# Graph layer L2 on Trainium2: reciprocal without Newton step and without GpSimd, whole 128x4096 buffers per instruction

## Chip, cores, metric

The kernel runs on one core of one Trainium2 chip. The metric is device time in microseconds (us) for one execution of the whole program. Engines: TensorE (PE; PEld are its weight loads), VectorE (DVE), ScalarE (ACT), GpSimd (POOL), SyncE (SP, which here only issues DMAs).

## What is computed

Four graph layers L0 to L3 follow one another on x (4096x128, float32) with one 4096x4096 matrix adj; each is `x = layernorm(x + layer(x, adj))`. L0 is a two-step wavelet layer (four products with adj), L1 a two-head attention, L3 a product followed by a maximum over neighbours. The change is in L2 and in the product of L3. Cut to what matters:

```
def L2(z, dist, W, B, mu, sigma):
    h = z @ W + B
    mask = (dist < 0.5) & ~eye
    r = where(mask, dist, 1.0)
    S = where(mask, exp(-(1/r - 1/mu)**2 / (2*sigma**2)), 0.0)
    return S @ h

def L3(x, adj, weight, bias):
    out = max(adj @ (x @ weight) + bias, 0)
    return row-wise maximum of out over the neighbours in adj
```

## The kernel before, in words

**Data.** adjT (the transposed matrix) comes in slices. Four buffers A0 to A3, each 128x4096 float32 (2 MB), hold two 128x2048 tiles each: two blocks of 128 source rows (j, j+1) times one half h of the target columns. A product runs over h = 0, 1 and within each over 32 blocks; so there are 64 tiles, or 32 buffers full. `load_A` (L301) fills a buffer. VS holds copies of the two 128x128 feature blocks that belong to a buffer (`load_V`, L306, a DMA inside the chip). `product` (L654) multiplies: per tile four float32 matmuls of 128x512 (L687; each appears as two passes in the trace, so two records), accumulating over 32 tiles in PSUM banks 0 to 3. The same four banks serve both halves. At the end of a half, ACT copies them to OT (`half_out`, L809, in L2; `evacuate`, L870, elsewhere) before PE starts the next half.

**L2 in the kernel before.** Each 128x2048 tile goes through this chain; U is a ring of eight tiles, T of two:

- `cut` (L1385, DVE): L1391 sets entries of 0.5 or more to zero, L1400 multiplies one 128x128 block by a mask DD (the diagonal block by notid, the others by ones; DD is picked by a register).
- `guess` (L1033, ACT): step 0 (L1039) is Ln(a + tiny), step 1 (L1043) is Exp(-u), a first reciprocal. A table load stands before each run of four Ln and each run of four Exp.
- Newton step: POOL computes T = A * U (L549), DVE `newton` (L1442, L1445) computes U = (T - 2) * U.
- `square`: for tiles 0, 2, 4, 6 of 8 (DVE_SQUARES) on DVE, L1453 (scale and bias) and L1455 (u * u); for the others on ACT (L1064).
- `weight` (L1058, ACT): L1072 is Exp(-u), the finished weights.
- PE multiplies VS by U (`product(..., weights=True)`).

**Order.** All orders are written out by hand and tied by semaphores. DVE's loop is: four cuts of the next group, then four newtons with the two squares of the present one, twice per iteration (L1469 ff.). ACT's loop is `batch` (L1076): four Ln, then four times Exp and weight of the group before. SP issues a new load of a buffer after POOL has read it (t_made, L422 ff.) and then the load of VS when PE has finished with it. The first cuts and Ln are done ahead of L2: DVE makes four cuts at the end of L1, before the loop that finishes L1 (L1411, L1419); ACT makes four Ln after its part of that loop (L1026, L1030) and before its Sqrt for the layer norm (`normalise`, L917, L920).

**L3 in the kernel before** is `product(USES_L3)` in a loop with VS, and `evacuate` with Relu. Meanwhile DVE makes lists of neighbours (L1491 to L1518) from cand2, which SP loads at the start of L3. After that the maximum over neighbours (PE L797, DVE L1573 and L1558, POOL L574) runs; the change does not touch it.

Of the kernel before, what the change touches and what calls it, by code (L numbers as in the profile page):

```python
# [18 lines left out]
DVE_SQUARES = (0, 2, 4, 6)  # L19
# [20 lines left out]
USES_L3 = USES_L2 + 2 * ITERS  # L40
# [4 lines left out]
def program(nc, x, xT, adj, adjT, W1, f1, W2, f2, ff0, ff0T, ff1T, attc, g1, b1, g2, b2,  # L45
            L2W, L2B, mu, sigma, L3W, L3b, out):
    with ExitStack() as ctx:
# [248 lines left out]
        def _(sp):
# [116 lines left out]
            sp.wait_ge(mask_made, L1_LOADS * 4)  # L413
            for b in range(NBUF):
                load_A(b, 2 * b, 0)
            sp.wait_ge(x_ready, 2)
            sp.dma_start(BB, L2B.partition_broadcast(P)).then_inc(l2c_in, 16)
            sp.wait_ge(v_ready, 10)
            for b in range(NBUF):
                load_V(b, 2 * b, V[:, :, :])  # L420
            with sp.Fori(1, 2 * ITERS) as n:
                h = sp.snap(n // ITERS)  # L422
                first = sp.snap((n * 8 + h * 16) % NT, max_val=NT - 8)
                for step in range(NBUF + 2):
                    if step < NBUF:
                        sp.wait_ge(t_made, 8 * n + (2 * step - 6))
                        load_A(step, sp.snap(first + 2 * step, max_val=NT - 2), h)
                    if step >= 2:
                        b = step - 2
                        sp.wait_ge(a_out[b], n + USES_L2)  # L430
                        load_V(b, sp.snap(first + 2 * b, max_val=NT - 2), V[:, :, :])


            for b in range(NBUF):
                sp.wait_ge(a_out[b], USES_L3)
            sp.dma_start(cand2.rearrange("p t n -> p (t n)"), cand_d).then_inc(cand_in, 16)
            product_loads(USES_L3, V[:, :, :], 0, 11, False)
# [35 lines left out]
        def _(pool):  # L473
# [121 lines left out]
        def _(pe):  # L595
# [58 lines left out]
            def product(u0, aofs=0, p=None, weights=False):  # L654
# [15 lines left out]
                with pe.Fori(0, 2) as h:  # L670
                    pe.wait_ge(acc_free, 4 * (u0 // (2 * ITERS)) * 2 + 4 * h)

                    def one(it, first, last):
                        u = pe.snap(h * ITERS + it)
                        for b in range(NBUF):
                            if not weights:
                                pe.wait_ge(a_in[b], 16 * u + 16 * (u0 + 1 + aofs))
                            pe.wait_ge(vs_in[b], 16 * u + 16 * (u0 + 1))
                            for m in range(8):
                                jj, k = m // 4, m % 4  # L680
                                if weights:
                                    if k == 0:
                                        pe.wait_ge(e_made, 8 * u + (2 * b + jj + 1))
# [17 lines left out]
                    if p is not None:  # L701
                        turned_half(h)
# [991 lines left out]
```

## Time and profile before

| | |
|---|---|
| median of 3 runs | 3339.27 us (3337.97 to 3340.48) |
| the profiled execution | 3337.65 us |
| its span in the trace | 3336.1 us |
| L0 (with neighbour search) | about 0 to 1240 us |
| L1 | about 1240 to 1750 us |
| L2, first DVE work on it after its features to last copy out of PSUM | 1762.44 to 2453.61 us |
| product of L3 | 2491.24 to 2717.65 us |
| maximum over neighbours, end | about 2720 to 3336 us |
| busy over the span: PE, DVE, ACT, POOL | 75%, 72%, 30%, 25% |

How to read it: the span is the time from the first to the last instruction of the profiled execution; some 1.6 us lie around it. A share of busy time is a mean over stages with different limits, so it has to be read per stage.

### The profile page before, as it was taken

What the parts mean: (1) busy time and instruction counts of PE and PEld (TensorE: products, weight loads), DVE (VectorE), ACT (ScalarE), POOL (GpSimd) and SP (SyncE); (2) the same over time, 40 slices, a digit from 0 to 9 for tenths busy, and PEclk for the clock granted to TensorE, in tenths of its full rate; (3) what the DMA queues carried; (4) which work ended last, traced back from release to release, by engine and by line L of the source; (5) the groups of instructions that cost most, each with busy time, mean ns of one, the idle gap of its engine ahead of it and who ended that gap; (6) DMA issues with size and microseconds to landing.
All of it is one profiled execution on the core that took longest, in us unless ns stands there. A gap on an engine that the chain in (4) does not pass through costs nothing.

```text
span 3336.1 us, 35504 instructions
## 1 busy us (share of the span) xinstructions
PE 2518.0 (75%) x10725; PEld 1410.2 (42%) x10789; DVE 2389.9 (72%) x3572; ACT 1005.5 (30%) x1176; POOL 839.9 (25%) x706
## 2 busy tenths in 40 slices
PE   7999999999999569999943444444469967667773
PEld 3444444444444369999932111111134433223221
DVE  3665665666566557777689999999977417768776
ACT  1222122122221443333276666666630020000000
POOL 2000000000000000000004555555510016666663
PEclk9999999999999779999976777776679989879897
DMA  7888887888788154444302333322139857776663
GB/s 290 316 298 294 316 297 267 319 297 312 270 299 295 44 224 142 152 163 152 125 3 84 107 107 107 107 95 93 56 134 324 310 167 154 117 103 121 115 103 46
DMA packets 160711, 610.81 MB, mean 183 GB/s; under 512 B 16688, under 2 KB 62160, under 8 KB 111088
## 3 DMA queue, kind: packets, MB, share of 16 engines
q1 hardware_dynamic: 138256, 551.78, 46.2%
q0 software_dynamic: 22368, 57.87, 10.4%
q8 instruction: 54, 0.88, 0.1%
q14 instruction: 33, 0.27, 0.0%
HBM read 538.15 MB, written 39.98 MB: 173 GB/s over the span
## 4 chain that ended last, share of the span: by engine, by line
PE 54%; DVE 20%; issue 12%; DMA 5%; POOL 4%; ACT 3%; POOLq 1%; DVEq 1%; ACTq 0%; SPq 0%
PE PS L687 34%; PE PS L748 14%; DVE A L1391 4%; DVE R L1445 4%; DVE R L1453 3%; POOL R L574 3%; DMA R<-table_d,R 3%; PE PS L797 2%; DVE R L1455 2%; PE PS L648 2%; DVE OT L1573 2%; DVE st L1191 1%; PE PS L640 1%; POOLq L582 1%; ACT X L924 1%
## 5 line engine op out<-in xcount | busy, mean ns | idle before, releaser
L687 PE MATMUL PS<-A,VS 128*128 128x512 f32 x2560 | 1179.1, 603 | 42.3 <-DMA VS<-R 12.6
L687 PEld LDWEIGHTS PS<-A,VS 128*128 128x128 f32 x2560 | 470.4, 192 | 497.5 <-issue 492.9
L687 PE MATMUL PS<-R,VS 128*128 128x512 f32 x512 | 302.7, 753 | 387.3 <-ACT R L1072 387.1
L797 PE MATMUL PS<-A 128*128 128x512 fp8e4 x1536 | 385.4, 408 | 173.6 <-DVE OT L1573 148.5
L748 PE MATMUL PS<-R 128*128 128x129 f32 x4096 | 461.0, 276 | 31.2 <-DVE R L1363 29.2
L549 POOL TENSOR_TENSOR R<-A,R 128x2048 f32<-128x2048 f32 x64 | 379.4, 5935 | 388.5 <-DVE R L1445 299.9
L748 PEld LDWEIGHTS PS<-R 128*128 128x128 f32 x4096 | 460.4, 193 | 31.9 <-issue 31.9
L1155 DVE TENSOR_SCALAR R<-PS 128x512 fp8e4<-128x512 f32 x256 | 177.0, 691 | 376.8 <-ACT R L843 376.8
L1363 DVE SCALAR_TENSOR_TENSOR R<-R,VS 128x1024 f32<-128x1024 f32 x256 | 325.5, 1283 | 103.3 <-PE PS L748 94.7
L843 ACT ACTIVATE R<-PS,cols 128x512 fp8e4<-128x512 f32 x256 | 175.9, 687 | 734.8 <-PE PS L640 427.4
L574 POOL DMA_INDIRECT R<-table_d,R x360 | 344.7, 958 | 129.0 <-issue 102.5
L687 PEld LDWEIGHTS PS<-R,VS 128*128 128x128 f32 x512 | 120.0, 245 | 569.3 <-ACT R L1072 431.2
L797 PEld LDWEIGHTS PS<-A 128*128 128x128 bf16 x1536 | 151.9, 103 | 406.8 <-issue 272.3
L1573 DVE TENSOR_TENSOR OT<-OT,PS 128x2048 f32 x128 | 291.6, 2278 | 25.3 <-PE PS L797 25.2
L524 POOL DMA_DIRECT2D onehot_d<-R x64 | 34.6, 541 | 958.6 <-ACT R L843 870.6
L1166 DVE MAX8 R<-PS 128x8 bf16<-128x128 bf16 x1024 | 225.9, 282 | 13.3 <-PE PS L648 13.3
L1011 ACT ACTIVATE VS<-A 128x1024 bf16<-128x1024 f32 x128 | 135.0, 1059 | 291.4 <-DVE R L1363 291.4
L1558 DVE TENSOR_REDUCE V<-R 128x512 f32 (+1 forms) x128 | 129.0, 1010 | 115.7 <-DMA R<-table_d,R 115.7
L1455 DVE TENSOR_TENSOR R<-R 128x2048 f32<-128x2048 f32 x32 | 203.0, 6344 | 1.1
L920 ACT ACTIVATE rstd<-rstd 128x32 f32<-128x32 f32 x7 | 1.6, 229 | 622.9 <-DVE rstd L1196 622.9
L1072 ACT ACTIVATE R<-R 128x2048 f32<-128x2048 f32 x64 | 122.3, 1910 | 188.8 <-DVE R L1455 187.8
L1157 DVE SCALAR_TENSOR_TENSOR R<-PS,R 128x512 bf16<-128x512 f32 x256 | 173.9, 679 | 0.0
(185 smaller groups left out, 2142.1 us busy)
## 6 DMA issues: line engine op xcount, KB each, us to landing
A<-in_adjT SPq DMA_DIRECT2D x224, 2048.0 KB, 8.6
onehot_d<-R POOLq DMA_DIRECT2D x128, 256.0 KB, 3.9
A<-onehot_d SPq DMA_DIRECT2D x64, 512.0 KB, 6.1
VS<-V SPq DMA_DIRECT2D x128, 128.0 KB, 8.2
VS<-R SPq DMA_DIRECT2D x64, 128.0 KB, 8.7
A<-R SPq DMA_DIRECT2D x32, 192.0 KB, 7.3
R<-table_d,R POOLq DMA_INDIRECT x360, 4.3
R<-rows_d SPq DMA_DIRECT2D x8, 512.0 KB, 5.7
```

The source lines that it names most:

```text
L549: pool.tensor_tensor(T[:, k % 2, :], A[b][:, jj * HALF:(jj + 1) * HALF], U[:, k, :], ALU.mult)\
L574: pool.indirect_dma_start(G[:, w, e, :], None, table_d, bass.IndirectOffsetOnAxis(ap=ixs[:, w, e:e + 1], axis=0))\
L687: ins = pe.matmul(bank(k), VS[:, b, jj, :], rhs, start=first and b == 0 and jj == 0, stop=last and b == NBUF - 1 and jj == 1)
L748: last = pe.matmul(region_of(k, it), QA[:, S % 3, k, it * P:(it + 1) * P], Hs[:, (8 * q + s) % NT, k * (P + 1):(k + 1) * (P + 1)], start=s ...
L797: last = pe.matmul(bank(4 * (g % 2) + c), ob[:, e, jj, :], hot[:, k, jj, c * BANK:(c + 1) * BANK], start=e == 0, stop=e == 2)
L843: act.activation(SB[:, w, 0, s * BANK:(s + 1) * BANK], bank(4 + s % 2), ACT.Relu, bias=cols[:, 7:8], saturate=False).then_inc(y_act, 1)
L1155: dve.tensor_scalar(SB[:, w, 1, s * BANK:(s + 1) * BANK], y, RANK - 1, None, ALU.is_equal, saturate=False)
L1157: dve.scalar_tensor_tensor(out=Kb[:, s % 2, :], in0=y, scalar=RANK - 1.5, in1=Mk[:, w, s * BANK:(s + 1) * BANK], op0=ALU.is_lt, op1=ALU.mu ...
L1166: last = dve.max(m8[:, w, 4 * (s - 1) + k, :], tb[:, k * P:(k + 1) * P])
L1363: dve.scalar_tensor_tensor(out=QA[:, S % 3, k, :], in0=Bx[:, k, q % 2, :], scalar=dst2[:, j, k:k + 1], in1=Mt[:, s % 2, :], op0=ALU.max, o ...
L1455: dve.tensor_tensor(u, u, u, ALU.mult).then_inc(sqd_made, 1)
L1573: dve.tensor_tensor(half, half, src, ALU.max).then_inc(px_free, 1)
```

## The change

- L2 works on pairs: every DVE and ACT instruction takes a whole buffer of 128x4096 (the pair p, 32 of them). U is a ring of four pairs; T and DD are gone.
- `cut(p)`: one threshold instruction per pair. The multiplication by notid is made only for the 16 pairs in which the tiles hold a diagonal block (p = 0 to 7 and 16 to 23), two per pair.
- No Newton step and no POOL work in L2. DVE `difference(p)` computes U = (A - mu) * U directly from ACT's reciprocal, so that (1/r - 1/mu) comes out up to a factor, which is put in the scale of the later Square or Exp. DVE squares three pairs of four (k = 0, 2, 3) with one instruction; the scaling instruction L1453 is gone. ACT squares the fourth (k = 1).
- One ACT table set that holds both Ln and Exp is loaded explicitly, once ahead and once at the start of L2's loop.
- Leads: three cuts and two complete Ln + Exp pairs are done ahead of L2.
- Order by hand and unrolled: DVE turn g is cut(g+3), difference(g+1) with its square; ACT turn g is Ln(g+2), Exp(g+2), weight(g).
- SP reloads a buffer after `difference` has read it (z_made). VS is used neither in L2 nor in L3: PE reads the features from V.
- The second half of a product accumulates in banks 4 to 7, in L2 and in L3, so PE needs no empty bank to go on. Both products are unrolled. The first four loads of L3 are issued in L2's last turns, ahead of the load of cand2.

The core of the diff:

```
-DVE_SQUARES = (0, 2, 4, 6)
+DVE_SQUARES = (0, 2, 3)
+TILES = 2 * NT
+PAIRS = TILES // 2
+CUT_LEAD = 3
+LOG_LEAD = 2
+DIFF_LEAD = 1
...
-            with pool.Fori(0, 2 * ITERS) as n:
-                for k in range(8):
-                    b, jj = k // 2, k % 2
-                    pool.wait_ge(u_made, 8 * n + (k + 1))
-                    pool.wait_ge(n_made, 8 * n + k)
-                    pool.tensor_tensor(T[:, k % 2, :], A[b][:, jj * HALF:(jj + 1) * HALF], U[:, k, :], ALU.mult)\
-                        .then_inc(t_made, 1)
...
+            def logarithm(p):
+                act.wait_ge(cut_made, p + 1)
+                if p >= 4:
+                    act.wait_ge(u_free, 2 * p - 6)
+                act.activation(pair(p), A[p % NBUF][:, :], ACT.Ln, bias=cols[:, 13:14]).then_inc(log_made, 1)
+            def inverse(p):
+                act.wait_ge(log_made, p + 1)
+                act.activation(pair(p), pair(p), ACT.Exp, scale=-1.0).then_inc(u_made, 1)
+            def weight(p):
+                u, k = pair(p), p % 4
+                if k in DVE_SQUARES:
+                    act.wait_ge(sqd_made, len(DVE_SQUARES) * (p // 4) + DVE_SQUARES.index(k) + 1)
+                    act.activation(u, u, ACT.Exp, scale=cols[:, 12:13]).then_inc(e_made, 1)
+                else:
+                    act.wait_ge(z_made, p + 1)
+                    act.activation(u, u, ACT.Square, scale=cols[:, 11:12]).then_inc(sq_made, 1)
...
+                    act.activation(u, u, ACT.Exp, scale=-1.0).then_inc(e_made, 1)
+            act.preload_act_table_set("natural_log_exp_and_others")
+            for g in range(LOG_LEAD):
+                logarithm(g)
+            for g in range(LOG_LEAD):
+                inverse(g)
             normalise(5, X, X)
...
+            act.preload_act_table_set("natural_log_exp_and_others")
+            for g in range(PAIRS):
+                if g + LOG_LEAD < PAIRS:
+                    logarithm(g + LOG_LEAD)
+                    inverse(g + LOG_LEAD)
+                weight(g)
...
+            def difference(p):
+                u, k = U[:, 2 * (p % 4):2 * (p % 4) + 2, :].rearrange("p w n -> p (w n)"), p % 4
+                dve.wait_ge(u_made, p + 1)
+                dve.scalar_tensor_tensor(out=u, in0=A[p % NBUF][:, :],
+                                         scalar=cols[:, 8:9], in1=u, op0=ALU.subtract, op1=ALU.mult).then_inc(z_made, 1)
+                if k in DVE_SQUARES:
+                    dve.wait_ge(z_made, p + 1)
+                    dve.tensor_tensor(u, u, u, ALU.mult).then_inc(sqd_made, 1)
...
+            for g in range(DIFF_LEAD):
+                difference(g)
+            for g in range(PAIRS):
+                if g + CUT_LEAD < PAIRS:
+                    cut(g + CUT_LEAD)
+                if g + DIFF_LEAD < PAIRS:
+                    difference(g + DIFF_LEAD)
...
+            for g in range(TILES):
+                pe.wait_ge(e_made, g // 2 + 1)
+                for c in range(4):
+                    last = pe.matmul(bank(4 * (g // NT) + c), V[:, block_of(g), :],
+                                     U[:, g % 8, c * BANK:(c + 1) * BANK], start=g % NT == 0, stop=g % NT == NT - 1)
+                last.then_inc(u_free, 1)
```

**What moves on DVE.** Before, part of DVE's loop in L2: the last cut of a group with its mask, then two newtons with one square (A1 is the buffer, R the region that holds U and T).

```order
L1391 SCALAR_TENSOR_TENSOR A1<-A1 128x2048
L1393 REGISTER_ALU
L1400 ISA
L1400 TENSOR_TENSOR A1<-A1,R 128x128
L1444 ISA
L1445 SCALAR_TENSOR_TENSOR R<-R 128x2048
L1452 REGISTER_ALU
L1453 TENSOR_SCALAR R<-R,cols 128x2048
L1454 ISA
L1455 TENSOR_TENSOR R<-R 128x2048
L1445 SCALAR_TENSOR_TENSOR R<-R 128x2048
```

Now, DVE right after the features of L2, turns 0 and 1 (L1373 and L1381 are the cut, L1393 the difference, L1397 the square):

```order
L1397 TENSOR_TENSOR R<-R 128x4096
L1373 SCALAR_TENSOR_TENSOR A3<-A3 128x4096
L1381 TENSOR_TENSOR A3<-A3,notid 128x128 x2
L1393 SCALAR_TENSOR_TENSOR R<-A1,cols,R 128x4096
L1373 SCALAR_TENSOR_TENSOR A0<-A0 128x4096
L1381 TENSOR_TENSOR A0<-A0,notid 128x128 x2
L1393 SCALAR_TENSOR_TENSOR R<-A2,cols,R 128x4096
L1397 TENSOR_TENSOR R<-R 128x4096
```

Per pair, two or three instructions of double width (and two of 128x128 where there is a diagonal) stand where seven or eight stood for the same data, and none of them reads anything that POOL has made.

**What moves on ACT.** Before, one batch of ACT's loop (L1039 Ln, L1043 first reciprocal, L1064 square, L1072 weight):

```order
L1039 ACT_TABLE_LOAD
L1039 ACTIVATE R<-A2,cols 128x2048
L1037 REGISTER_ALU
L1039 ACTIVATE R<-A2,cols 128x2048
L1037 REGISTER_ALU
L1039 ACTIVATE R<-A3,cols 128x2048
L1037 REGISTER_ALU
L1039 ACTIVATE R<-A3,cols 128x2048
L1043 ACT_TABLE_LOAD
L1043 ACTIVATE R<-R 128x2048
L1068 ISA
L1072 ACTIVATE R<-R 128x2048
```

Now, from the layer norm's end to the end of turn 2 (L1032 Ln, L1037 reciprocal, L1044 weight, L1047 and L1049 square and weight of k = 1):

```order
L1061 ACTIVATE OT<-PS 128x512 x8
L1067 ACT_TABLE_LOAD
L1032 ACTIVATE R<-A2,cols 128x4096
L1037 ACTIVATE R<-R 128x4096
L1044 ACTIVATE R<-R,cols 128x4096
L1032 ACTIVATE R<-A3,cols 128x4096
L1037 ACTIVATE R<-R 128x4096
L1047 ACTIVATE R<-R,cols 128x4096
L1049 ACTIVATE R<-R 128x4096
L1032 ACTIVATE R<-A0,cols 128x4096
L1037 ACTIVATE R<-R 128x4096
L1044 ACTIVATE R<-R,cols 128x4096
```

One table load stands at the head, and none between the Ln and the Exp behind it, to the end of L2.

## Rows read from the trace of the kernel before

**Rows 1.** Windows view, L2 (busy us and instructions by engine, clock, DMA).

```profile
1762.44:2453.61 691.17, 302.69 (x512) 119.98 (x512) 665.13 (x248) 456.92 (x255) 375.28 (x65) 0.70 0.26 91
```

**Rows 2.** Groups by line in L2: count, busy us, mean ns, idle before and releaser.

```profile
L549 POOL TENSOR_TENSOR R<-A,R 128x2048 f32<-128x2048 f32 x64 | 379.4, 5935 | 388.5 <-DVE R L1445 299.9 <-ACT R L1043 88.1 <-issue 0.3
...
L1455 DVE TENSOR_TENSOR R<-R 128x2048 f32<-128x2048 f32 x32 | 203.0, 6344 | 1.1
L1445 DVE SCALAR_TENSOR_TENSOR R<-R 128x2048 f32<-128x2048 f32 x64 | 144.6, 2279 | 0.0
...
L1453 DVE TENSOR_SCALAR R<-R,cols 128x2048 f32<-128x2048 f32 x32 | 112.7, 3521 | 1.2
L1400 DVE TENSOR_TENSOR A<-A,R (+1 forms) x60 | 72.5, 1209 | 13.0 <-DVE A L1391 12.9
```

**Rows 3.** Timeline of DVE, then of POOL, in L2: start us, us.

```profile
1776.45 2.28 DVE L1445 SCALAR_TENSOR_TENSOR R<-R 128x2048 f32<-128x2048 f32 x1
1778.77 1.35 DVE L1453 TENSOR_SCALAR R<-R,cols 128x2048 f32<-128x2048 f32 x1
1780.15 6.48 DVE L1455 TENSOR_TENSOR R<-R 128x2048 f32<-128x2048 f32 x1
1786.55 4.48 DVE L1445 SCALAR_TENSOR_TENSOR R<-R 128x2048 f32<-128x2048 f32 x2
...
1778.87 5.60 POOL L549 TENSOR_TENSOR R<-A,R 128x2048 f32<-128x2048 f32 x1 [12.40 <-DVE R L1445]
```

**Rows 4.** Groups by line: the 128x4096 instructions outside L2.

```profile
L1524 DVE TENSOR_TENSOR R<-V,R 128x4096 f32<-128x4096 f32 x1 | 4.4, 4424 | 94.0 <-ACT R L1113 94.0
...
L1113 ACT ACTIVATE R<-V 128x4096 bf16<-128x4096 f32 x1 | 3.6, 3617 | 0.1
```

**Rows 5.** Timeline of DVE, the first cuts ahead of L2.

```profile
1703.28 2.29 DVE L1391 SCALAR_TENSOR_TENSOR A<-A 128x2048 f32<-128x2048 f32 x1
1705.60 0.29 DVE L1400 TENSOR_TENSOR A<-A,R 128x128 f32<-128x128 f32 x1
1705.81 2.28 DVE L1391 SCALAR_TENSOR_TENSOR A<-A 128x2048 f32<-128x2048 f32 x1
```

**Rows 6.** Timeline of ACT, from the end of L1 to L2.

```profile
1730.87 1.28 ACT L1039 ACT_TABLE_LOAD   x1
1732.17 7.68 ACT L1039 ACTIVATE R<-A,cols 128x2048 f32<-128x2048 f32 x4
1739.87 1.28 ACT L920 ACT_TABLE_LOAD   x1
1742.28 0.23 ACT L920 ACTIVATE rstd<-rstd 128x32 f32<-128x32 f32 x1 [1.13 <-DVE rstd L1196]
...
1755.44 7.31 ACT L1043 ACTIVATE R<-R 128x2048 f32<-128x2048 f32 x4
```

**Rows 7.** Timeline of PE in L2: two bursts of 16 passes.

```profile
2109.57 10.18 PE L687 MATMUL PS<-R,VS 128*128 128x512 f32 x16 [6.55 <-ACT R L1072]
...
2442.67 8.83 PE L687 MATMUL PS<-R,VS 128*128 128x512 f32 x16 [2.04 <-ACT R L1072]
```

**Rows 8.** Timeline of ACT, the last copy out of PSUM of L2.

```profile
2451.54 2.06 ACT L815 ACTIVATE OT<-PS 128x512 f32<-128x512 f32 x4 [4.59 <-PE PS L687]
```

**Rows 9.** DMA issues in L2: count, KB each, median us to landing.

```profile
A<-in_adjT SPq DMA_DIRECT2D x26, 2048.0 KB, 8.2
```

**Rows 10.** Chain that ended last, the product of L3: start us, us.

```profile
2489.17 2.03 DMA VS<-V
2491.24 111.81 PE PS L687 x256
...
2605.81 111.84 PE PS L687 x256
```

**Rows 11.** Windows view in L3's product, columns as in rows 1.

```profile
2500.00:2550.00 50.00, 50.00 (x118) 22.10 (x117) 35.47 (x115) 0.00 (x0) 0.00 (x0) 1.00 0.88 315
2605.00:2615.00 10.00, 9.19 (x18) 4.02 (x19) 6.96 (x23) 0.59 (x2) 0.00 (x0) 0.83 0.54 210
```

More of the change, by code:

```diff
@@ L417, in _ @@
             sp.dma_start(BB, L2B.partition_broadcast(P)).then_inc(l2c_in, 16)
-            sp.wait_ge(v_ready, 10)
+            for g in range(8, TILES, 2):
+                sp.wait_ge(z_made, g // 2 - 3)
+                load_A(g // 2 % NBUF, block_of(g), g // NT)
             for b in range(NBUF):
[L420 to L435, printed above, removed]
+                sp.wait_ge(z_made, PAIRS - 4 + b + 1)
+                load_A(b, 2 * b, 0)
+            sp.wait_ge(u_free, TILES)
             sp.dma_start(cand2.rearrange("p t n -> p (t n)"), cand_d).then_inc(cand_in, 16)
-            product_loads(USES_L3, V[:, :, :], 0, 11, False)
+            for g in range(8, TILES, 2):
+                sp.wait_ge(a_out[g // 2 % NBUF], USES_L3 + g // 8)
+                load_A(g // 2 % NBUF, block_of(g), g // NT)
             sp.wait_ge(zero_made, 1)
@@ L652, in _, with product @@
             UNIT_AT = {2 + 3 * s + 16 * w: (w, s) for w in range(2) for s in range(5)}
[L654 removed]
+            def product(u0, p):
                 def turned_half(h):
@@ L691, in one @@
                                     ins.then_inc(a_out[b], 1)
-                                if first and p is not None and 8 * b + m == 2:
+                                if first and 8 * b + m == 2:
                                     pe.wait_ge(ms_free, 4 * h + (8 * p + 8))
-                                if p is not None and 8 * b + m in UNIT_AT:
+                                if 8 * b + m in UNIT_AT:
                                     unit_step(*UNIT_AT[8 * b + m], u + u0)
@@ L700, in product @@
                     one(ITERS - 1, False, True)
-                    if p is not None:
-                        turned_half(h)
+                    turned_half(h)
             pe.wait_ge(x_in, 16)
@@ L709, in _ @@
             for p in range(4):
-                product(2 * ITERS * p, p=p)
+                product(2 * ITERS * p, p)
                 ms.n += 8
@@ L767, in _ @@
             features(lambda t: OT[:, t * P:(t + 1) * P], Wt[:, 2, :])
-            product(USES_L2, weights=True)
+            pe.wait_ge(v_ready, 10)
+            drain()
+            for g in range(TILES):
[4 more added lines that the diff above has]
+                last.then_inc(u_free, 1)
             pe.wait_ge(ot_ready, 10)
@@ L778, in _ @@
             features(lambda t: OT[:, t * P:(t + 1) * P], Wt[:, 3, :])
-            product(USES_L3, aofs=A_L1)
+            pe.wait_ge(v_ready, 11)
+            drain()
+            for g in range(TILES):
+                b, jj = g // 2 % NBUF, g % 2
+                if jj == 0:
+                    pe.wait_ge(a_in[b], 16 * (USES_L3 + A_L2 + g // 8 + 1))
+                for c in range(4):
+                    last = pe.matmul(bank(4 * (g // NT) + c), V[:, block_of(g), :],
+                                     A[b][:, jj * HALF + c * BANK:jj * HALF + (c + 1) * BANK],
+                                     start=g % NT == 0, stop=g % NT == NT - 1)
+                if jj == 1:
+                    last.then_inc(a_out[b], 1)
             pe.wait_ge(ot_ready, 19)
@@ L1056, in _ @@
             act.wait_ge(inv_made, 1)
[L1058 to L1095 removed]
+            act.preload_act_table_set("natural_log_exp_and_others")
[4 more added lines that the diff above has]
+                weight(g)
+                if g == NT // 2 + 1:
+                    act.wait_ge(u_free, NT)
+                    half_out(0, ACT.Copy)
+            act.wait_ge(u_free, TILES)
+            half_out(1, ACT.Copy)
             act.wait_ge(acc_free, 40)
@@ L1107, in _ @@
             to_v(V[:, :, :])
-            evacuate(USES_L3, ACT.Relu, bias=cols[:, 4:5])
+            for h in range(2):
+                act.wait_ge(a_out[NBUF - 1], USES_L3 + ITERS * (h + 1))
+                half_out(h, ACT.Relu, bias=cols[:, 4:5])
             act.wait_ge(acc_free, 48)
@@ L1403, in _ @@
             after(did(dve.tensor_scalar(X[:, :, :], X[:, :, :], -1.0, None, ALU.add)))
-            dve.wait_ge(dd_made, 1)
-            for k in range(4):
-                cut(k, 0)
+            for g in range(CUT_LEAD):
+                cut(g)
             for g in range(17):
```

205 lines of the change are left out of this document (61 added, 144 removed).

## Prediction, made before the changed kernel had run

> **What bounds the kernel now.** I read the windows view of L2 first. In its 691.2 us DVE is busy 665.1 (96%), ACT 456.9, POOL 375.3, PE 302.7 at a mean granted clock of 0.70 [rows 1]. So DVE sets L2's length. The groups by line say what fills it, and the means are odd: L1455, a 128x2048 product of a tile with itself, takes 6.34 us, L1445 of the same size 2.28, L1453 3.52, and L1400, a 128x128 product, 1.21 [rows 2]. A 128x4096 product elsewhere takes only 4.42 [rows 4], and the 128x128 one 0.29 [rows 5]. The timeline shows why. POOL's L549 runs from 1778.87 to 1784.47; DVE's L1455 is issued at 1780.15, inside it, and ends at 1786.63, 2.2 us after POOL, which is about its own time. L1453, finished before POOL's real work, took 1.35 [rows 3]. DVE's long times are waits for POOL. Priced at their short values the excess is 32 x (6.34 - 2.2) = 132 us for L1455, 32 x (3.52 - 1.35) = 69 for L1453, 60 x (1.21 - 0.29) = 55 for L1400: 256 of the 665 us [rows 2, 3, 5].
>
> The product of L3 is bound by PE: two halves of 111.8 us each, with 2.76 us between them [rows 10], PE always busy at full clock in the middle, DMA at 0.88 and 315 GB/s [rows 11].
>
> **Durations at the new size.** Two independent 128x2048 DVE instructions take 4.48 together, so the second starts 2.20 after the first; a dependent one starts 2.32 after [rows 3]. A 128x4096 one takes 4.42 [rows 4], so I take 4.35 from start to start when independent, 4.46 when the next one needs its result. That is twice 2.2: the doubled size as such saves about 0.05 us per pair of instructions and I give it no more weight than that. On ACT, 128x4096 takes 3.62 [rows 4]; four Exp of 2048 take 7.31, each start 1.80 after the last, four Ln 7.68, or 1.90 each [rows 6]; an operand from cols costs that 0.1. So Exp is 3.62 (3.52 when overlapped), Ln, Square and the scaled Exp 3.72 (3.63), each 0.1 more if dependent.
>
> **1. Ahead of L2.** Four small cuts cost 4 x 2.53 = 10.1 us [rows 5]. Three large ones, each with two diagonal blocks, cost 4.46 + 2 x 0.21 = 4.88, together 14.6: +4.5 us, on the path, because DVE goes without a gap from there through the end of L1. ACT ends its part of L1 4.5 us later, at 1735.4 instead of 1730.87. Then come the table load (1.30), two Ln (7.35), two Exp (7.2) and the load for Sqrt (1.28): Sqrt can start at 1752.5. Before, it started at 1742.28, after ACT had even waited 1.1 us for DVE [rows 6]. So L2 starts **10.2 us** later.
>
> A rule weighed: in the rows the first Ln starts 0.02 us after the 1.28 us table load ends [rows 6], and I count 1.30 per switch. The Trainium skill ("ScalarE: Activation LUTs", What ACT_TABLE_LOAD costs) gives 2.66 us for every switch, load and drain; by that this part would be 2.8 us longer and the sum 3049. The trace does not show the drain, so the rows decide.
>
> **2. L2.** From its first DVE instruction DVE has 29 cuts x 4.35 = 126.2; the diagonals of the 13 pairs left, 13 x (0.11 + 0.42) = 6.9; 32 differences, 24 of them before a dependent square, 24 x 4.46 + 8 x 4.35 = 141.8; 24 squares x 4.35 = 104.4. Sum 379.3 us, against 665.1 busy before. Nothing here touches POOL.
>
> Does anything make DVE wait? ACT: its work from Ln(2) on is 30 x (3.73 + 3.52) + 24 x 3.63 + 8 x (3.73 + 3.52) + 2.1 = 365 us, under DVE's, with ACT ahead by two pairs (it can begin Ln(2) before DVE begins L2). difference(g+1) needs an Exp that ACT made a turn earlier; weight(g) needs a square that DVE made a turn earlier; around that loop lie one scaled Exp, Ln, Exp, difference, square, some 20 us, for a loop three turns (some 36 us) long. DMA: the reload of a buffer may start when its difference is done, and its next cut comes at the earliest 13 us later (three instructions), against 8.2 from issue to landing [rows 9]. PE: 16 passes per pair take 8.8 to 10.2 us, part of them at the low clock [rows 7], against 11.9 per pair on DVE. U's ring lets ACT's Ln of pair p wait for PE's pair p-4, which is over about one turn before. So I cost ACT, PE and DMA at nothing; their cover is 0.4, 2 and 5 us per pair, ACT's the thinnest.
>
> At the end: weight(31) 3.8, PE's last pair 8.8 [rows 7], the copy out of PSUM 2.1 [rows 8] and a tenth for the handoff: 14.8. L2 = 379.3 + 14.8 = 394.1, instead of 691.2: **-297.1 us**.
>
> **3. L3.** PE does not wait for VS (2489.17 to 2491.24: 2.1), not for the banks between the halves (2.8), and does not restart at the low clock: the 10 us after the gap have a clock of 0.83, so 1.7 us are lost there [rows 10, 11]. **-6.6 us**. Loads: 2 MB per 6.84 us of PE is what SP did before, and the VS traffic of 6% falls away. The load of cand2 comes behind four A loads now, but DVE needs it some 23 us later. The lists on DVE had 80 us to spare. Dropping VS loads in L2, the unrolled code, and the rest of the program: 0, nothing waits there.
>
> **Sum.** 10.2 - 297.1 - 6.6 = -293.5. Against the profiled execution: 3337.65 - 293.5 = 3044.2. The median of the runs lies 1.6 us above that execution, so **3046 us**. What can move it: 0.05 us per DVE instruction is 4 us; PE's last burst is between 6.8 and 13.7; some waits of ACT that reach DVE, 10 us. Own range 3036 to 3060.
>
> **Rivals.**
> *Lockstep of ACT and DVE.* ACT's turn is 10.9 us, but 14.5 where it squares; DVE's is 13.2, but 8.7 where it does not square. If the leads did not absorb this, every four turns would cost 10.9 + 14.5 + 13.2 + 13.2 = 51.8 us instead of DVE's own 3 x 13.2 + 8.7 = 48.3: 8 x 3.5 = +28, so 3074. For it: both engines would be over 90% busy. Against: leads of two and three pairs. Chance 0.14.
>
> *PE sets the pace at the low clock.* In L2 now the clock's mean is 0.70, and after a gap of 6.6 us a burst of 16 passes took 10.18 us, after 2.0 us 8.83 [rows 1, 7]. Sixteen passes take 6.84 at full clock (111.8 us less 1.7 for 256 passes, with a little overhead) and twice that, 13.7, at the low one [rows 10, 11]. If every burst ran low throughout, PE would need 32 x 13.7 = 438, plus 12.7 until the first weight and 2.1: 453 instead of 394, 3105 us. Against: every burst in the rows speeds up before its end, and a PE that is busy all the time, as it would then be, is granted full clock [rows 11]. The Trainium skill ("TensorE: Matmul & The Clock Gate", HAM oscillation) says that groups of matmuls with idle time between them each start cold again; the rows agree that they start so, but not that they stay so. Chance 0.07.
>
> *The change doesn't do what it says on ACT.* If the table still switched between Ln and Exp, 62 loads x 1.28 = +79 would make ACT the bound with 444, some 3118 us. The program order shows no load there. Chance 0.02.
>
> *DVE's long times are its own, not POOL's: slower.* If large products of SBUF data cost 3.2 us per 1024 columns whoever is running (L1455's 6.34 for 2048), all 85 DVE instructions of L2 would take 12.7 instead of 4.4: 85 x 8.3 = +705, about 3750 us. It decides against the change once their mean exceeds 4.4 + 293/85 = 7.9 us. Against: L1445, 64 times 2.28 [rows 2], and L1524's 4.42 [rows 4]. Chance 0.02.
>
> **How the numbers follow.** The forecast, with smaller slips, has 0.75. Its range and the lockstep case hold 0.8 and more, so the range goes to 3034 below (full clock at the end, shorter handoffs, a thing missed) and 3085 above (the lockstep case with its share of handoffs of some 0.3 us a turn). A difference of 0.2%, 7 us, is what measurement can tell here. Every case but the last lies over 200 us below the kernel before: faster 0.97, same 0.01, slower 0.02.
>
> **What would show it.** Right: the groups by line with 4.4 us for each 128x4096 DVE instruction; L2 about 394 us long from the first difference to the last copy; DVE over 94% busy in it, ACT near 93%, no POOL; two table loads ahead of L2 besides the Sqrt ones and none in it; Sqrt at about 1752; L3's product one stretch of some 221 us. Wrong: waits of DVE for ACT's Exp (lockstep), waits of ACT's Ln for PE (low clock), waits of cuts for DMA, or a start of L2 other than 1772.6.

## The result, and the profile of the changed kernel

| | kernel before | changed kernel |
|---|---|---|
| median | 3339.43 us, 4 runs (3337.97 to 3340.48) | 3047.1 us, 4 runs (3043.23 to 3057.72) |
| the profiled execution | 3337.65 us | 3043.23 us |
| its span | 3336.1 us | 3041.5 us |
| L2, first DVE work after its features to last copy | 691.17 us | 397.42 us |
| product of L3 | 226.4 us | 220.0 us |

The ratio is 0.913 (95% interval 0.9106 to 0.9154): **8.7% faster**. 3046 us was forecast; the sum stood at 3044.2 for a profiled execution, which took 3043.2.

First the windows view of the changed kernel, L2 and then the product of L3, columns as in [rows 1]:

```profile
1769.60:2167.02 397.42, 266.65 (x512) 109.51 (x512) 379.07 (x111) 359.84 (x107) 0.85 (x2) 0.84 0.46 170
```
```profile
2203.04:2423.05 220.01, 220.00 (x512) 97.19 (x512) 103.41 (x330) 2.42 (x4) 2.37 (x3) 1.00 0.72 268
```

DVE is 95% busy in L2, with 111 instructions where 248 stood [rows 1]; ACT is 91% busy, POOL is all but absent (two instructions of 0.85 us together, no part of L2's work), and PE's mean granted clock rose from 0.70 to 0.84. In L3, 512 passes run as one stretch at full clock. The groups by line in L2 of the changed kernel (count, busy us, mean ns, idle before and releaser):

```profile
L757 PE MATMUL PS<-R,V 128*128 128x512 f32 x512 | 266.7, 681 | 129.6 <-ACT R L1044 70.6 <-ACT R L1049 59.0
L1393 DVE SCALAR_TENSOR_TENSOR R<-A,cols,R 128x4096 f32<-128x4096 f32 x32 | 143.2, 4477 | 0.2 <-DVE V L1433 0.2
L1373 DVE SCALAR_TENSOR_TENSOR A<-A 128x4096 f32<-128x4096 f32 x29 | 128.1, 4417 | 0.0
...
L1037 ACT ACTIVATE R<-R 128x4096 f32<-128x4096 f32 x30 | 108.5, 3618 | 1.0
L1032 ACT ACTIVATE R<-A,cols 128x4096 f32<-128x4096 f32 x29 | 107.3, 3701 | 7.9 <-DVE A L1381 5.4 <-DVE A L1373 2.5
L1397 DVE TENSOR_TENSOR R<-R 128x4096 f32<-128x4096 f32 x24 | 106.2, 4425 | 0.8
L1044 ACT ACTIVATE R<-R,cols 128x4096 f32<-128x4096 f32 x24 | 88.8, 3699 | 17.2 <-DVE R L1397 17.2
...
L1381 DVE TENSOR_TENSOR A<-A,notid 128x128 f32<-128x128 f32 x26 | 6.4, 287 | 0.4
```

Each 128x4096 DVE instruction takes 4.42 to 4.48 us, as L1524 did in [rows 4], and the idle column of DVE's rows adds up to 1.4 us and names neither ACT, PE nor a DMA. The 128x128 products, 1.21 us on average before [rows 2], take 0.29, and nothing is left like L1455, which took 6.34 us for 128x2048. ACT's and PE's idle time ends with DVE's results or, for PE, ACT's weights: DVE sets the pace.

Ahead of L2, ACT's timeline (start us, us), to be held against [rows 6]:

```profile
1732.50 1.28 ACT L1051 ACT_TABLE_LOAD   x1
1733.80 7.31 ACT L1032 ACTIVATE R<-A,cols 128x4096 f32<-128x4096 f32 x2
1741.01 7.10 ACT L1037 ACTIVATE R<-R 128x4096 f32<-128x4096 f32 x2
1748.14 1.28 ACT L910 ACT_TABLE_LOAD   x1
1749.43 0.23 ACT L910 ACTIVATE rstd<-rstd 128x32 f32<-128x32 f32 x1
```

And DVE's, from the first cut (L1399 is the instruction before it) to its wait for that Sqrt and the first instruction of L2:

```profile
1696.70 2.29 DVE L1399 TENSOR_SCALAR X<-X 128x4096 f32<-128x4096 f32 x1 [2.33 <-ACT OT L914]
1699.03 4.43 DVE L1373 SCALAR_TENSOR_TENSOR A<-A 128x4096 f32<-128x4096 f32 x1
...
1717.62 0.69 DVE L1406 SCALAR_TENSOR_TENSOR R<-PS,R 128x512 f32<-128x512 f32 x1 [0.92 <-ACT R L1020]
...
1719.33 0.69 DVE L1406 SCALAR_TENSOR_TENSOR R<-PS,R 128x512 f32<-128x512 f32 x1 [0.42 <-ACT R L1020]
...
1749.69 0.35 DVE L1182 RECIPROCAL rstd<-rstd 128x32 f32<-128x32 f32 x1 [5.81 <-ACT rstd L910]
...
1769.60 4.48 DVE L1393 SCALAR_TENSOR_TENSOR R<-A,cols,R 128x4096 f32<-128x4096 f32 x1 [0.16 <-DVE V L1433]
```

From the first cut to the first instruction of L2 it is 1769.60 - 1699.03 = 70.57 us, against 1762.44 - 1703.28 = 59.16 before [rows 1, 5]: 11.4 more. The whole difference of the two spans, part by part: up to the first cut -4.3 (code that the change leaves alone; the profiled executions of the experiments, with the same code there, began the first cut at 1698.65 to 1702.58, so this is spread between executions), the lead +11.4, L2 -293.8, between L2 and L3's product -1.6 (37.63 to 36.02), that product -6.4. Sum -294.6, and the maximum stage took 618.4 both times.

### The profile page after: what moved, and what is told of

It reads as the page before. It is cut to its first block, busy times and chain, and to the rows that moved or that the text cites. A ratio compares the mean times of both kernels' runs of the same rounds, so it can differ in the third digit from the quotient of the medians.

```text
span 3041.5 us, 34181 instructions
## 1 busy us (share of the span) xinstructions
PE 2472.5 (81%) x10725; PEld 1396.9 (46%) x10789; DVE 2108.3 (69%) x3436; ACT 915.1 (30%) x1026; POOL 460.4 (15%) x640
## 4 chain that ended last, share of the span: by engine, by line
PE 60%; DVE 18%; issue 7%; DMA 5%; POOL 4%; ACT 4%; POOLq 1%; DVEq 0%; ACTq 0%; SPq 0%
PE PS L672 30%; PE PS L732 15%; PE PS L777 7%; DVE A L1373 5%; DVE R L1393 4%; POOL R L565 4%; DVE R L1397 3%; DMA R<-table_d,R 3%; PE PS L799 2%; DVE OT L1544 2%; PE PS L639 2%; PE PS L631 1%; DVE st L1175 1%; POOLq L573 1%; ACT X L914 1%
## 5 line engine op out<-in xcount | busy, mean ns | idle before, releaser
L672 PE MATMUL PS<-A,VS 128*128 128x512 f32 x2048 | 953.5, 603 | 38.9 <-DMA VS<-R 13.9
L672 PEld LDWEIGHTS PS<-A,VS 128*128 128x128 f32 x2048 | 371.6, 192 | 368.7 <-issue 367.0
L757 PE MATMUL PS<-R,V 128*128 128x512 f32 x512 | 266.7, 681 | 129.6 <-ACT R L1044 70.6
L757 PEld LDWEIGHTS PS<-R,V 128*128 128x128 f32 x512 | 109.5, 220 | 286.1 <-issue 146.2
L777 PE MATMUL PS<-A,V 128*128 128x512 f32 x512 | 220.0, 592 | 0.7 <-ACTq L896 0.7
L777 PEld LDWEIGHTS PS<-A,V 128*128 128x128 f32 x512 | 97.2, 190 | 122.9 <-issue 122.0
```

What stands on the lines that cost most here:

```text
L672: ins = pe.matmul(bank(k), VS[:, b, jj, :], rhs, start=first and b == 0 and jj == 0, stop=last and b == NBUF - 1 and jj == 1)
L757: last = pe.matmul(bank(4 * (g // NT) + c), V[:, block_of(g), :], U[:, g % 8, c * BANK:(c + 1) * BANK], start=g % NT == 0, stop=g % NT == ...
L777: last = pe.matmul(bank(4 * (g // NT) + c), V[:, block_of(g), :], A[b][:, jj * HALF + c * BANK:jj * HALF + (c + 1) * BANK], start=g % NT = ...
```

## The experiments

Three questions were open: whether POOL's absence makes the gain or the width or the tables do; what bounds L2 now; and whether the lead's cost can be had back. Runs are compared with the kernel before on the same chip (3333.3, 3334.2 or 3333.5 us). Measured a second time, the changed kernel took 3045.63 us (5 runs, 3044.07 to 3049.34), ratio 0.914 (0.9128 to 0.9153); L2 took 397.8 us in that profile, and the stretch from the first cut to L2 73.3 instead of 70.6.

**POOL put back alone.** POOL multiplies two halves of X into the free T, 64 times, once per tile. No engine uses the result, and nothing in L2 waits for it; only behind L2 does DVE wait for the last one, so that the room is free.

```
+            for g in range(TILES):
+                pool.wait_ge(u_made, g // 2 + 1)
...
+                pool.tensor_tensor(T[:, g % 2, :].rearrange("p (t c) -> p t c", c=P), X[:, 0:16, :], X[:, 16:32, :],
+                                   ALU.mult).then_inc(s_made, 1)
```

> The changed kernel plus 64 products of 128x2048 on POOL during L2 (on other data, into unused room, nobody in L2 waits for them, two per pair as before). Lock account: each keeps DVE out for its own 4.1 to 4.4 us, so DVE's instructions are stretched by some 260 us in all and L2 is 640 to 670 us, total some 3300. Rival (DVE's long times were its own or came from the dependence on POOL's result): L2 stays at 397, total 3045.

Measured 3303.4 us (one run); L2 took 654.2. POOL shares no data with DVE here, yet DVE's busy time went from 379 to 638, 259 more, where some 260 had been expected. Groups by line, then DVE's timeline and POOL's over the same stretch:

```profile
L1382 DVE SCALAR_TENSOR_TENSOR A<-A 128x4096 f32<-128x4096 f32 x29 | 231.9, 7998 | 0.0
L1402 DVE SCALAR_TENSOR_TENSOR R<-A,cols,R 128x4096 f32<-128x4096 f32 x32 | 193.3, 6042 | 0.2 <-DVE V L1442 0.2
L1406 DVE TENSOR_TENSOR R<-R 128x4096 f32<-128x4096 f32 x24 | 148.1, 6170 | 0.8
```
```profile
1948.18 4.42 DVE L1406 TENSOR_TENSOR R<-R 128x4096 f32<-128x4096 f32 x1
1952.53 8.75 DVE L1382 SCALAR_TENSOR_TENSOR A<-A 128x4096 f32<-128x4096 f32 x1
1961.19 8.77 DVE L1402 SCALAR_TENSOR_TENSOR R<-A,cols,R 128x4096 f32<-128x4096 f32 x1
```
```profile
1951.23 14.45 POOL L551 TENSOR_TENSOR R<-X 128x2048 f32<-128x2048 f32 x2 [11.76 <-ACT R L1046]
```

The numbers read as taking turns (where POOL's own work starts inside its records is worked out, not seen). L1406 ends at 1952.60. POOL's product, issued at 1951.23, runs for some 4.3 us; L1382 runs its 4.42 from about 1956.9 to 1961.28; POOL's second product fills 1961.28 to 1965.68; L1402 runs from there to 1969.96. Each instruction does its own time whole and first waits out the other's; the recorded 8.75 is the two added (4.42 + 4.33). The Trainium skill ("SBUF — State Buffer", Who interferes with whom) says this of a DVE instruction with two SBUF inputs and a GpSimd one that reads SBUF: whoever starts first holds the ports for the whole instruction. The trace agrees, for scalar_tensor_tensor as for tensor_tensor. This settles the rival that DVE's long times were its own.

**The kernel before without POOL's work.** T is filled with ones once; the Newton step is left out, so that DVE's and ACT's instructions stay as they were and only their numbers lose their sense. SP's condition for reloading a buffer goes from t_made to u_made in the same way.

```
-                    pool.tensor_tensor(T[:, k % 2, :], A[b][:, jj * HALF:(jj + 1) * HALF], U[:, k, :], ALU.mult)\
-                        .then_inc(t_made, 1)
+            pool.memset(T, 1.0).then_inc(t_made, 1)
...
-                dve.wait_ge(t_made, 8 * n + (k + 1))
+                dve.wait_ge(u_made, 8 * n + (k + 1))
```

> The kernel before without POOL's product A * U: T is set to ones once, so DVE's newton and all else keep their size and order; the Newton step is therefore left out of the computation. Lock account: DVE's 665 us fall to some 415, then ACT with its table loads (464 us of work) is the bound and L2 is 460 to 480 us, total some 3115; so three quarters of the gain of the change come from POOL's absence alone. Rival: L2 stays near 691.

Measured 3106.76 us (3106.02 to 3107.51), ratio 0.9319 (0.93 to 0.9338). Windows view of its L2, and two groups:

```profile
1761.16:2227.16 466.00, 266.38 (x512) 106.68 (x512) 407.51 (x248) 450.40 (x255) 0.85 (x2) 0.80 0.37 136
```
```profile
L1067 ACT ACTIVATE R<-R 128x2048 f32<-128x2048 f32 x64 | 121.6, 1902 | 1.7 <-DVE R L1450 0.7
...
L1450 DVE TENSOR_TENSOR R<-R 128x2048 f32<-128x2048 f32 x32 | 73.4, 2293 | 1.1
```

The same 248 DVE instructions take 407.5 us instead of 665.1 [rows 1]: 257.6 us of waiting for POOL, where 256 had been worked out. L2 fell by 225, not by 258, since ACT became the bound: 450 of 466 us, hardly a wait (the group that makes the finished weights, L1067, waited 1.7 us in all; its forerunner L1072 waited 188.8 in the kernel before). So 225 of L2's 294 us come from POOL's absence alone, and the other 69 from what relieves ACT and DVE after that. DVE waited 20.2 us for loads of A there, without becoming the bound. How these 69 divide among the one table set, the dropped Newton and scaling instructions, the share of squares and the second set of banks was not measured one by one.

**One table set, in the kernel before.** The combined set is loaded ahead of L2 and once per pass of ACT's loop; POOL stays.

```
+            act.preload_act_table_set("natural_log_exp_and_others")
             with act.Fori(0, 2 * ITERS - 1) as n:
+                act.preload_act_table_set("natural_log_exp_and_others")
                 batch(4, n, n)
```

> The kernel before with the combined table set loaded explicitly, once per pass of ACT's loop in L2 and once ahead of it, so that the 32 or so loads between Ln and Exp go; all else as before, POOL's product too. ACT in L2 falls from 457 to some 420 us busy. DVE sets L2's length there, with POOL, so by my reading the time falls by under 7 us: 3327 to 3337 beside the kernel before (3334). If instead ACT's loads were part of the 691 us of L2 (POOL waits 300 us of its idle time for L1443's or L1445's results), the time falls by 20 to 40 us, to about 3300.

Measured 3332.89 us, 10 runs, against 3333.5: ratio 1.0001 (0.999 to 1.0012). ACT has 7 table loads in L2 instead of 30, its work there fell from 456.9 to 427.2 us, and L2 stayed at 690.9:

```profile
1761.76:2452.70 690.94, 301.15 (x512) 120.30 (x512) 664.92 (x248) 427.21 (x232) 375.06 (x65) 0.70 0.26 91
```

**The table switches put back into the changed kernel.** A load stands ahead of each Ln and each Exp behind it, 60 in all.

```
-            act.preload_act_table_set("natural_log_exp_and_others")
             for g in range(PAIRS):
                 if g + LOG_LEAD < PAIRS:
+                    act.preload_act_table_set("natural_log")
                     logarithm(g + LOG_LEAD)
+                    act.preload_act_table_set("exp_and_others")
                     inverse(g + LOG_LEAD)
```

> The changed kernel with a table load before every Ln and every first Exp of L2's loop (60 instead of 1). Rows account: +75 us of ACT, 1.28 each with no drain beside it; ACT is then the bound, with 440 us, and L2 is 440 to 455 us, total 3085 to 3105. With a load and drain of 2.66 each: ACT 522, L2 530 us, total 3175. Rival (ACT has room): no change.

Measured 3110.65 us (one run), L2 462.0: 64.6 more than the changed kernel has, and some 7 over the expected upper end. ACT's timeline shows why:

```profile
2002.12 3.69 ACT L1044 ACTIVATE R<-R,cols 128x4096 f32<-128x4096 f32 x1
2005.83 1.28 ACT L1069 ACT_TABLE_LOAD   x1
2007.12 3.71 ACT L1032 ACTIVATE R<-A,cols 128x4096 f32<-128x4096 f32 x1
2010.85 1.28 ACT L1071 ACT_TABLE_LOAD   x1
2012.15 3.62 ACT L1037 ACTIVATE R<-R 128x4096 f32<-128x4096 f32 x1
```

To be held against three instructions of the changed kernel:

```profile
1805.20 3.69 ACT L1044 ACTIVATE R<-R,cols 128x4096 f32<-128x4096 f32 x1
1808.80 3.69 ACT L1032 ACTIVATE R<-A,cols 128x4096 f32<-128x4096 f32 x1
1812.53 3.62 ACT L1037 ACTIVATE R<-R 128x4096 f32<-128x4096 f32 x1
```

A load takes 1.28 us, and the instruction behind it starts 0.01 to 0.02 us after its end. In the changed kernel the Ln starts 3.60 us after a weight, so the two overlap by 0.1; the load ahead of Ln takes that away. The Exp starts 3.73 us after the Ln whose result it needs, so there the load takes no overlap away. A turn of ACT without a square has grown from 10.85 to 13.55 us, or 2.70 for two loads; 30 turns make 81 us, where 75 had been expected. From the start of L2 to the end of its last weight (2219.25) ACT needed 444.0 us, 4 more than the 440 expected. The last 3 us of the miss are at the end: from there to the last copy it took 18.0 us and not up to 15, since PE had a burst of 48 passes (23.05 us) before it, as in the changed kernel. Loads between Ln and Exp are worth nothing in the kernel before (23 fewer changed nothing) and much here (60 more cost 65 us).

**Half the width.** Every 128x4096 instruction of DVE and ACT in L2 is cut into two of 128x2048; semaphores and order stay. L1373 stands for all eight:

```
-                ins = dve.scalar_tensor_tensor(out=a, in0=a, scalar=0.5, in1=a, op0=ALU.is_lt, op1=ALU.mult)
+                for j in range(2):
+                    h = a[:, j * HALF:(j + 1) * HALF]
+                    ins = dve.scalar_tensor_tensor(out=h, in0=h, scalar=0.5, in1=h, op0=ALU.is_lt, op1=ALU.mult)
```

> The changed kernel with each of its 128x4096 DVE and ACT instructions in L2 written as two of 128x2048, waits still by pair. My account (fixed cost per instruction only): two halves start 2.20 apart instead of one of 4.35, +0.06 us for each of 85 DVE instructions in L2, +5; ACT +0.09 for each of 106, which DVE covers; two us more ahead of L2. L2 402 to 405 us instead of 397.4, DVE instructions 2.28 each, total 3 to 10 us above the changed kernel. Rival (the width is what brought the gain): L2 above 450 us.

Measured 3054.42 us (3050.41 to 3056.1), ratio 0.916 (0.9145 to 0.9175); L2 406.3, 8.9 more. DVE is busy for 386.9 us in it instead of 379.1: 0.09 us for each of the 85 instructions, where the prediction had 0.05. The spans differ by 3052.4 - 3041.5 = 10.9, the medians by 7 to 9 (3054.42 against 3047.1 and 3045.63): so much, some 0.3%, is the width worth. Ahead of L2 it took 70.6 us as the changed kernel did, and not the 2 more that were expected. The groups show 2.28 to 2.35 us each:

```profile
L1412 DVE SCALAR_TENSOR_TENSOR R<-A,cols,R 128x2048 f32<-128x2048 f32 x64 | 147.4, 2345 | 0.2 <-DVE V L1456 0.2
L1390 DVE SCALAR_TENSOR_TENSOR A<-A 128x2048 f32<-128x2048 f32 x58 | 130.1, 2284 | 0.0
```

All of L1412's 64 instructions take the longer time: the operand from cols costs 0.06 us each time (2.345 against 2.284 here, 4.48 against 4.42 at full width), and two halves pay it twice. Hence 0.13 us more per difference and 0.07 per cut or square.

**More and fewer squares on DVE.** The table of pairs whose square is DVE's has one entry more, or one less.

```
-DVE_SQUARES = (0, 2, 3)
+DVE_SQUARES = (0, 1, 2, 3)
```

> The changed kernel with all four squares of four on DVE (DVE_SQUARES = 0, 1, 2, 3). DVE gets 8 more squares of 4.42 us, 35.4 us, and ACT loses 8 of 3.69, so ACT has 335 us of work. If DVE is the bound of L2, L2 is 35 us longer by the sum, less what the better tail gives back (PE's last pairs no longer bunch behind ACT's square of pair 29, 2 us): 397.4 + 35.4 - 2 = 431 us, the total about 3078. If ACT and DVE limit each other (lockstep), the work taken from ACT shortens its long turns by 3.7 and the sum is off: L2 at 405 to 420. If PE at its low clock limits, L2 stays at 397.

Measured 3080.85 us (one run); L2 1775.74 to 2204.84, 429.1 us, so +31.7 for 35.4 of DVE work, less a better end (from DVE's last instruction to the last copy 13.0 us instead of 17.1). DVE is the bound, to within what the end gives.

```
-DVE_SQUARES = (0, 2, 3)
+DVE_SQUARES = (0, 2)
```

> The changed kernel with two squares of four on DVE (DVE_SQUARES = 0, 2). DVE loses 8 squares, 35.4 us: 344 us of work. ACT gets 8 more of 3.69, 29.5 us: 389 us by its busy time in L2 of the changed kernel, and some 5 more before L2's first difference. So the bound passes to ACT: by its work alone L2 is about 389 + 2 (last copy) + 7 to 10 (PE's last pair) = 400 us, 3 more than the changed kernel, plus waits for the handoffs with DVE, up to 15 us: 400 to 415, total about 3046 to 3061. If DVE were all that limits, L2 would fall to 362 (total 3012); that it does not is the test of ACT's thin cover. Idle time of DVE should be 45 us and more, released by ACT.

Measured 3055.21 us (one run); L2 410.6: 13.2 longer, though DVE has 34.4 us less to do. The windows view of both L2, the fifth number being ACT's busy time, and in the second kernel DVE's one waiting group:

```profile
1775.74:2204.84 429.10, 295.56 (x512) 119.91 (x512) 414.52 (x119) 335.12 (x98) 0.85 (x2) 0.79 0.42 157
```
```profile
1775.58:2186.19 410.61, 267.94 (x512) 110.25 (x512) 344.68 (x103) 386.56 (x114) 0.85 (x2) 0.83 0.44 164
```
```profile
L1393 DVE SCALAR_TENSOR_TENSOR R<-A,cols,R 128x4096 f32<-128x4096 f32 x32 | 143.4, 4480 | 37.0 <-ACT R L1037 36.9 <-DVE V L1433 0.2
```

The bound passes to ACT at once: of the shares tried, two, three and four of four, three is the best, and the cover over ACT is as thin as the prediction had it. DVE's wait for ACT, 36.9 us, is less than the 45 and more that had been expected.

**Shorter lead.** The second Ln and Exp of the lead go behind the copies (L1061), and the third cut goes into DVE's gap ahead of the features.

```
-            for g in range(LOG_LEAD):
-                logarithm(g)
-            for g in range(LOG_LEAD):
-                inverse(g)
+            logarithm(0)
+            inverse(0)
...
+            logarithm(1)
+            inverse(1)
...
-            for g in range(CUT_LEAD):
+            for g in range(CUT_LEAD - 1):
                 cut(g)
...
+            cut(CUT_LEAD - 1)
```

> The changed kernel with Ln and Exp of pair 1 moved from ahead of the layer norm's Sqrt to after the copies to OT, and the third leading cut moved into the gap in which DVE waits for the features. In the profile of the changed kernel ACT kept DVE waiting 5.8 us before Sqrt, and the third cut takes 4.9 us ahead of the loop that ends L1. Expected: the stretch from the first cut to the first difference falls from 70.6 us by 9 to 11; L2's length unchanged (397); total 9 to 11 us lower than the changed kernel. Rival (ACT's start with one pair less of lead sets L2's pace): L2 longer by up to 7, total 3 to 4 lower.

Measured 3036.46 us (3034.11 to 3042.11), ratio 0.9116 (0.9101 to 0.913): 9.2 below the changed kernel beside it. ACT's timeline, with the wait for DVE as in [rows 6] back in the place of DVE's 5.81 us for ACT:

```profile
1739.55 1.28 ACT L910 ACT_TABLE_LOAD   x1
1742.28 0.23 ACT L910 ACTIVATE rstd<-rstd 128x32 f32<-128x32 f32 x1 [1.45 <-DVE rstd L1180]
```

L2 began 59.75 us after the first cut, as it did in the kernel before (59.16), against 70.57 in the changed kernel: the longer lead was to be had back. The median fell by 9.2 and not by 10.8, and in the profile L2 took 399.0 us instead of 397.4, 1.5 of it in PE's last burst (23.91 us instead of 22.39).

**The same, with squares (1, 2, 3).** ACT squares the first pair of four, so that the last pair it squares is 28 and not 29.

```
-DVE_SQUARES = (0, 2, 3)
+DVE_SQUARES = (1, 2, 3)
```

> As lead_short, and ACT squares the pairs k = 0 instead of k = 1 (DVE_SQUARES = 1, 2, 3; the same work on each engine). ACT's first weight can then start after one DVE instruction instead of two, and near the end ACT has no square three pairs before the last, so PE gets its last three pairs less bunched (22.4 us of PE in one piece at the end of the changed kernel). Expected: L2 2 to 5 us shorter than in lead_short. Rival (DVE's end sets the end anyway): same as lead_short within 1 us.

Measured **3028.95 us** (3026.24 to 3033.8), ratio 0.9086 (0.9073 to 0.9098): 7.5 under the last one, 16.7 under the changed kernel, the fastest here. L2 accounts for 5.4 of the 7.5; where the rest lies is open, since the profiled execution was the slowest of the five and its span is only 1.5 us under the last one's (its lead took 63.0 us instead of 59.75 with the same code, L2's features 9.47 instead of 7.38). L2 took 393.6 instead of 399.0, at the upper end of the 2 to 5 us expected. PE's last three pairs, first in the changed kernel, then here:

```profile
2142.53 22.39 PE L757 MATMUL PS<-R,V 128*128 128x512 f32 x48 [8.11 <-ACT R L1049]
```
```profile
2134.70 20.87 PE L757 MATMUL PS<-R,V 128*128 128x512 f32 x48 [2.31 <-ACT R L1044]
```

In the changed kernel ACT's square of pair 29 makes PE wait 8.1 us, and three pairs follow in one burst behind it. Counted from the start of L2, the burst begins at 370.7 us here and at 372.9 there, and it takes 1.5 us less; together the 3.8 us by which L2 is shorter than the changed kernel's 397.4. The length of such a burst also varies: 22.4 to 23.9 us in four profiles of kernels with squares (0, 2, 3).

**L3's product in four banks.** The second half goes back to banks 0 to 3 and waits for ACT's copies.

```
+                if g == NT:
+                    pe.wait_ge(acc_free, 44)
...
-                    last = pe.matmul(bank(4 * (g // NT) + c), V[:, block_of(g), :],
+                    last = pe.matmul(bank(c), V[:, block_of(g), :],
```

> The changed kernel with L3's product in banks 0 to 3 for both halves again (PE waits for the copies between the halves). Expected from the rows of before (a gap of 2.8 us, and 1.7 lost at the low clock after it): L3's product 224.5 us instead of 220.0. Rival (the loop or VS made the difference): 220 to 221.

Measured 3050.52 us (one run). PE's timeline:

```profile
2207.35 110.13 PE L779 MATMUL PS<-A,V 128*128 128x512 f32 x256 [0.73 <-ACTq L898]
2319.99 111.83 PE L779 MATMUL PS<-A,V 128*128 128x512 f32 x256 [2.51 <-ACT OT L882]
```

224.5 instead of 220.0 us, as expected. The half that PE enters almost without a pause (0.73 us) takes 110.1, the one after 2.5 us of waiting 111.8, with a mean granted clock of 0.83 in its first 10 us. In the profiled execution of the kernel before both halves paid that [rows 10]; it is not paid every time, as the step on L3 below shows.

## Why the prediction came out right, step by step

- **Why DVE was slow.** The excess of 256 us by which POOL lengthened DVE's instructions was the core of the argument; the run without POOL measured 257.6, and POOL alone, put back, cost 257 us of L2. Both sides agree.
- **DVE's sum, 379.3 us.** From 1769.60 to the end of its last instruction at 2149.93 DVE needed 380.3 (the last one is `2145.51 4.42 DVE L1397`). The durations (4.42, 4.48 with cols) and the overlaps held.
- **The end of L2, 14.8 us.** It was 17.1: from the end of DVE's last instruction, at 2149.93, to 2167.02. The step that failed is "PE's last pair 8.8": PE had not one pair left but parts of three (its last burst of 48 passes, shown above, began at 2142.53). The sum took PE's work per pair, not which pair ACT squares near the end. In the run with (1, 2, 3), where PE's last burst begins 2.3 us earlier, the end took 13.2 us (2144.44 to 2157.67), and with all squares on DVE 13.0.
- **Ahead of L2, +10.2 us.** It was +11.4. Three cuts cost 14.6 as worked out, but the 4.5 us did not pass unchanged through L1's last loop, whose end on ACT came 5.9 later by distance from the first cut. "DVE goes without a gap from there through the end of L1" was wrong for 1.3 us (0.92 + 0.42, the rows above): while DVE cut for longer, PE sat idle for 6.97 us, and its next passes ran slowly. PE after the cuts, before and changed:

```profile
1714.13 2.95 PE L630 MATMUL PS<-ff1s,R 128*128 128x128 f32 x24 [2.50 <-DVE R L1411]
```
```profile
1714.36 5.90 PE L621 MATMUL PS<-ff1s,R 128*128 128x128 f32 x31 [6.97 <-DVE R L1406]
```

  0.19 us per pass instead of 0.12; the granted clock from 1714 to 1720 was 0.59, and 1.00 before.

  Even +11.4 is the lower of two values. With the same code up to there the stretch took 73.3 us in the changed kernel's second profile and 73.1 to 73.2 in four experiments (table switches, all squares, fewer squares, four banks), some 14 more than before. In these five, L2's features took PE 9.5 to 9.8 us; in the first profile, and in all three profiles of the kernel before and its variants (leads of 59.2 to 60.1), they took 7.38. That the profiled execution, against which the sum is held, was one with 7.38 is luck. The prediction also named a start of L2 other than 1772.6 as a sign of being wrong: it was 1769.60, because the first cut came 4.3 us earlier, ahead of all that the change touches; measured from there, L2 began 1.2 later than forecast.
- **The table.** Two loads ahead of L2 and none in it, 1.28 us each, with the next instruction 0.01 to 0.02 us behind. Sixty switches put back made ACT the bound and lengthened L2 by 64.6 us. The Trainium skill ("ScalarE: Activation LUTs", What ACT_TABLE_LOAD costs) gives 2.66 us for a switch, 1.38 of it a drain; sixty drains would have added 83 us more, and the trace does not show them. Sqrt came at 1749.43, or 50.4 after the first cut; forecast was 1752.5 with 49.2.
- **L3, -6.6 us.** It was -8.0, but part of this is not the change's. The product alone gave -6.4, where the sum had 4.5 (2.8 for the gap, 1.7 for the restart): the first half had restarted slowly too, for 1.7 more. The missing wait for VS gave -2.1, of which 0.5 was lost elsewhere in the 36 us between L2 and L3. The restart is a term that the prediction read from one execution. The two experiments on the kernel before have its L3 code and the same gaps of 2.8 us, and in both profiles each half took 110.1 us, at a granted clock of 1.00. PE in the one with one table set:

```profile
2490.81 110.14 PE L687 MATMUL PS<-A,VS 128*128 128x512 f32 x256 [2.77 <-DMA VS<-V]
2603.73 110.13 PE L687 MATMUL PS<-A,VS 128*128 128x512 f32 x256 [2.79 <-ACT OT L888]
```

  The product took 223.05 us there. So taking out the gap is worth 3.0 us (223.05 to 220.01) in any of these executions, and the other 3.4 only where PE restarts at the low clock. What decides that was not tried.
- **Rivals.** Lockstep (3074) did not come: DVE had no wait for ACT. But it was near: eight squares moved to ACT made 37 us of such waits. PE at the low clock (3105) did not come: bursts of 16 passes took 7.13 to 10.20 us, against 11.9 per pair on DVE (at full clock 7.13, where the prediction had worked out 6.84). Tables (3118): the run with switches took 3110.65, so the price was about right, only the case did not occur. DVE slow of itself (3750): refuted.

The errors of the parts, +1.2, +3.3 and -1.4, and the chance gain of 4.3 ahead of the change all but cancel: the sum is closer than its terms, and that it came within 1 us is luck. The mechanism, POOL's work inside DVE's durations and DVE as the bound after it, is not.

## What to carry to other kernels

When POOL and DVE both read SBUF, add POOL's own time to DVE's and compare that sum with doing POOL's part elsewhere or not at all; a DVE instruction whose duration varies by factors between equal shapes, as from 4.42 to 8.75 us here, may be waiting inside its own record. The worth of an edit depends on what bounds at that moment: 23 table loads fewer gave 0 us while POOL held DVE up, and 60 more cost 65 us once it did not, so the common table must be priced after the other edits. And work put ahead of a stage to fill a pipeline is paid on the path there: the least lead that keeps the bound engine fed is enough, and the last elements' order deserves its own look. And a few us read from one profile, such as a slow restart of PE, should be looked for in a second one before they are counted.

## What was not expected of the hardware

- A POOL product that reads only X and writes only T stretched a DVE scalar_tensor_tensor on other buffers from 4.42 to 8.75 us; POOL's own records were 4.5 us at the shortest and 7.1 on average.
- The same 64 passes of L2's features took PE 7.38 us in one execution and 9.78 in another of the same kernel, at granted clocks of 1.00 and 0.74 in that stretch; the start of L2 moved by 2.4 us with them:

```profile
1761.32 7.38 PE L621 MATMUL PS<-Wt,OT 128*128 128x128 f32 x64 [0.86 <-ACTq L1063]
```
```profile
1761.31 9.78 PE L621 MATMUL PS<-Wt,OT 128*128 128x128 f32 x64 [0.82 <-ACTq L1063]
```

- Executions of the changed kernel spread over 14.5 us in the first measurement and 5.3 in the second; those of the kernel before over 2.5 and 11. Why code that is the same in all of them reaches the first cut up to 4.6 us apart (1698.65 to 1703.28) was not tried.
